# First group of a two-layer convolution kernel: load order, eight mixing banks, and who scales the weights

**Profiler page.** The page is one execution under the profiler, slowest core; times in us unless marked ns, Lnnn a source line. Parts: engine busy times, 40 slices in busy tenths (PEclk is TensorE's granted clock), DMA queues, the critical chain, the costliest instruction groups (busy, mean ns, idle before and its releaser), DMA issues. The chain is left out here.

```text
span 2553.6 us, 50874 instructions
## 1 busy us (share of the span) xinstructions
PE 2318.9 (91%) x19130; PEld 1538.9 (60%) x19130; DVE 1623.3 (64%) x2941; ACT 1523.6 (60%) x2824; POOL 336.3 (13%) x196
## 2 busy tenths in 40 slices
PE   2579999999999999969999999688878999999998
PEld 2346666666666666635666666488874655655554
DVE  6677777777777777737777777411113666666665
ACT  5756666666666665427777777311116666667664
POOL 5752222222222222100000000000000000000000
PEclk7789999999999999989999999898899999999999
DMA  7748576757576756326656666599975555555553
GB/s 280 267 171 282 206 245 206 244 206 251 208 250 208 254 198 223 128 93 205 200 195 195 205 203 204 197 375 377 377 259 199 190 195 201 188 190 205 188 187 123
DMA packets 257524, 560.44 MB, mean 219 GB/s; under 512 B 13776, under 2 KB 161744, under 8 KB 256208
## 3 DMA queue, kind: packets, MB, share of 16 engines
q1 hardware_dynamic: 248208, 509.96, 57.4%
q0 software_dynamic: 9152, 48.17, 5.3%
HBM read 386.74 MB, written 171.34 MB: 219 GB/s over the span
## 5 line engine op out<-in xcount | busy, mean ns | idle before, releaser
L744 PE MATMUL pc<-xh,wdh 128*128 128x392 f16 x1536 | 508.6, 331 | 13.9 <-issue 6.7
L744 PE MATMUL pc<-xl,wdh 128*128 128x392 f16 x1536 | 509.1, 331 | 0.0
L744 PE MATMUL pc<-xh,wdl 128*128 128x392 f16 x1536 | 507.9, 331 | 0.0
L689 PEld LDWEIGHTS pm<-bg,wr 128*128 128x128 f16 x6456 | 226.7, 99 | 88.6 <-issue 32.8
L689 PE MATMUL pm<-bg,wr 128*128 128x64 f16 x6456 | 236.7, 194 | 44.5 <-DVE pm L534 32.3
L1204 PE MATMUL pq<-dq,tz 128*128 128x224 f32 x1024 | 211.1, 372 | 58.2 <-issue 34.7
L1204 PEld LDWEIGHTS pq<-dq,tz 128*128 128x128 f32 x1024 | 205.6, 202 | 63.8 <-issue 36.9
L553 DVE SCALAR_TENSOR_TENSOR xg<-pc,xg 128x392 f32<-128x392 f32 x384 | 204.2, 559 | 52.9 <-PE pc L744 44.2
L527 DVE SCALAR_TENSOR_TENSOR wdl<-pm,wdh 128x512 f16<-128x512 f32 x192 | 131.7, 687 | 166.2 <-ACT sm L405 90.7
L330 POOL TENSOR_TENSOR xl<-xw,xh 128x1568 f16<-128x1568 f32 x64 | 189.4, 2960 | 210.7 <-ACT xh L447 210.5
L744 PEld LDWEIGHTS pc<-xh,wdl 128*128 128x128 f16 x1536 | 150.6, 98 | 107.7 <-issue 3.5
(11 more groups left out here) (159 smaller groups left out, 4230.1 us busy)
## 6 DMA issues: line engine op xcount, KB each, us to landing
wr<-wpair SPq DMA_DIRECT2D x252, 512.0 KB, 3.9
vd<-dt SPq DMA_DIRECT2D x32, 1024.0 KB, 6.2
tz<-gd SPq DMA_DIRECT2D x16, 2048.0 KB, 19.2
dq<-vd SPq DMA_DIRECT2D x8, 4096.0 KB, 25.8
od<-ot SPq DMA_DIRECT2D x8, 3584.0 KB, 22.2
hq<-hd SPq DMA_DIRECT2D x32, 896.0 KB, 4.7
wt<-od SPq DMA_DIRECT2D x32, 896.0 KB, 4.8
x1s<-xg POOLq DMA_DIRECT2D x64, 392.0 KB, 3.6
```

The costliest lines, as they stand in the source:

```text
L689: last = pe.matmul(dst, w[:, wk, jb * P:(jb + 1) * P], bg[:, gk].rearrange("p (b j) -> p b j", b=GS), start=(n == 0 and jb == 0), stop=(n ...
L744: last = pe.matmul(pc[k][:, 0:NT], wk[:, H, PH * cd + k, i, :], xk[:, i, c, k, dy:dy + IMG, :], start=(cd == 0 and wk is wdh and xk is xh) ...
```

**Starting point.**

- median of 3 runs: 2556.34 us (2555.19 to 2557.45)
- profiled execution: 2555.52 us, span 2553.6 us
- PE / VectorE / ScalarE / GpSimd busy: 91% / 64% / 60% / 13% of the span
- mean granted TensorE clock: 0.961
- mixing (L689) on PE, all groups: 236.7 us busy, 44.5 us idle before it
- low halves of the pixels on GpSimd (L330): 189.4 us busy, 2960 ns each
- PE busy in slices 1 to 3 of 40 (64 us each): 2, 5, 7 tenths

**Task.**

```python
def _L0_conv_ref(inputs, route_w, route_b, weight, bias):   # inputs (32, 256, 28, 28)
    se = inputs.reshape(b, c, -1).mean(axis=-1)
    gates = jax.nn.sigmoid(se @ route_w.T + route_b)        # (32, 8)
    w_dyn = (gates @ weight.T).reshape(b, C_OUT, c, K, K)   # weight (256*256*9, 8)
    def conv_one(xi, wi):
        return jax.lax.conv_general_dilated(xi[None], wi, window_strides=(1, 1),
                                            padding=[(1, 1), (1, 1)], ...)[0]
    out = jax.vmap(conv_one)(inputs, w_dyn)
    return out + bias.reshape(1, -1, 1, 1)
...
x = x + _L0_conv_ref(_gn(x), ...)
x = x + _L1_conv_ref(_gn(x), ...)
```

**Patch.**

- The four images are loaded first and the raw chunks after the routing weights; before, a chunk followed each image.
- The lead of the conversions (`LOOK`) is five chunks, not four.
- For odd chunks ScalarE scales the raw chunk in place and then makes the high half; GpSimd has only the subtraction left.
- The first 18 chunks are mixed into eight banks (`pm` and `pc`), and one counter `m_free` takes the place of four.
- In the first group the sums of three chunks are taken one chunk later by ScalarE and VectorE, and the high halves of the pixels two chunks later; the first chunks' conversions stand among the root, the scales and the gates.

```diff
-LOOK = 4
+LOOK = 5
...
+        def bank(g, H, m):
+            if isinstance(g, int) and g == 0 and not H:
+                return (pm + pc)[m % 8]
+            return pm[(NCH * H + m) % 4]
+        def freed(g, H, m):
+            return NCH * (2 * g + H) + 3 * (m // 3) + (1, 3, 2)[m % 3]
+        def had_bank(g, H, m):
             n = NCH * H + m
-            return n % 4, 2 * NCH // 4 * g + n // 4
+            if isinstance(g, int) and g == 0 and n < NCH + 4:
+                last = m - 8 if n < NCH else [k for k in range(NCH) if k % 8 == n % 4][-1]
+                return (0, 0, last) if last >= 0 else None
+            return (g, H, m - 4) if m >= 4 else (g, 0, NCH + m - 4) if H else (g - 1, 1, NCH + m - 4)
...
             for i in range(GS):
                 sp.dma_start(xg[:, i], image(i)).then_inc(x0_in[i], 16)
-                load_raw(i)
...
-            for r in range(GS, RING):
+            for r in range(RING):
                 load_raw(r)
...
             def raw_low(r):      # GpSimd
                 pool.wait_ge(hi_ok, r + 1)
-                pool.tensor_scalar(raw(r), raw(r), WS, None, ALU.mult).then_inc(lo_step, 1)
-                pool.wait_ge(lo_step, r // 2 + 1)
                 pool.tensor_tensor(pair(r)[:, 1], raw(r), pair(r)[:, 0], ALU.subtract).then_inc(lo_pool, 1)
...
             def raw_high(r):     # ScalarE
...
-                act.activation(pair(r)[:, 0], raw(r), ACT.Copy, scale=WS).then_inc(hi_ok, 1)
+                if r % 2:
+                    step(act.activation(raw(r), raw(r), ACT.Copy, scale=WS))
+                act.activation(pair(r)[:, 0], raw(r), ACT.Copy, scale=1.0 if r % 2 else WS).then_inc(hi_ok, 1)
...
-            for r in range(LOOK):
+            raw_high(0)
+            root(0)
+            for r in (1, 2):
                 raw_high(r)
-            root(0)
             gates(0)
+            for r in range(3, LOOK):
+                raw_high(r)
             for m in range(NCH):
                 for r in AHEAD[m]:
                     raw_high(r)
                 if m % 3 < 2:
                     taps_high(0, 0, m)
-                else:
-                    sums_high(0, 0, m // 3)
+                if m >= 3 and m % 3 == 0:
+                    sums_high(0, 0, m // 3 - 1)
+                if m >= 7 and m % 3 == 1 and m // 3 - 2 < 2 * CC:
+                    high(0, *divmod(m // 3 - 2, CC))
                 if m >= 4 and m % 3 == 1 and m // 3 - 1 < 2 * CC:
                     i, c = divmod(m // 3 - 1, CC)
                     normal(0, i, c)
-                if m >= 5 and m % 3 == 2 and m // 3 - 1 < 2 * CC:
-                    high(0, *divmod(m // 3 - 1, CC))
...
+            sums_high(0, 0, CC * 3 - 1)
...
-                if i % 2 and i < LOOK:      # VectorE, among the images' statistics
-                    raw_low(i - 1)
...
             variance(0)
+            raw_low(0)
             scales(0)
+            raw_low(2)
             gates(0)
+            raw_low(4)
...
-                if m >= 3 and m % 3 == 0:
+                taps_low(0, 0, m)
+                if m >= 3 and m % 3 == 1:
                     sums_low(0, 0, m // 3 - 1)
-                taps_low(0, 0, m)
...
-                need(pe, m_free[k], times)
+                if had_bank(g, H, m):
+                    pe.wait_ge(m_free, freed(*had_bank(g, H, m)))
```

More of the change, by code:

```diff
@@ L184, in routed_conv @@
         pstat, pgate = pc[1][:, 0:2 * GS * CC], pc[3][:, 0:GS]
-        small_in, lo_dve, lo_pool, hi_ok, bg_ok, lo_step = [sem("l0_" + n) for n in ("small_in", "lo_dve", "lo_pool", "hi_ok", "bg_ok", "lo_step")]
+        small_in, lo_dve, lo_pool, hi_ok, bg_ok = [sem("l0_" + n) for n in ("small_in", "lo_dve", "lo_pool", "hi_ok", "bg_ok")]
         raw_in, p_out = [sem(f"raw_in{k}") for k in range(RING)], [sem(f"p_out{k}") for k in range(RING)]
         w_in, x0_in, x_in = [[sem(f"{n}{k}") for k in range(4)] for n in ("wr_in", "x0_in", "xg_in")]
-        x1_out, m_free = [[sem(f"{n}{k}") for k in range(4)] for n in ("x1_out", "m_free")]
+        x1_out, m_free = [sem(f"x1_out{k}") for k in range(4)], sem("m_free")
         xs_in, xs_ok, st_ok, st_pe, st_free, sd_in, sd_ok, se_ok, gate_pe, gate_ok = [sem("l0_" + n) for n in (
@@ L233, in job, with by_image @@
             return PH * (2 * GS * g + GS * H + i)
-        def place(g, H, m):
-            n = NCH * H + m
-            return n % 4, 2 * NCH // 4 * g + n // 4
+        def bank(g, H, m):
[5 more added lines that the diff above has]
+        def had_bank(g, H, m):
+            n = NCH * H + m
+            if isinstance(g, int) and g == 0 and n < NCH + 4:
+                last = m - 8 if n < NCH else [k for k in range(NCH) if k % 8 == n % 4][-1]
+                return (0, 0, last) if last >= 0 else None
+            return (g, H, m - 4) if m >= 4 else (g, 0, NCH + m - 4) if H else (g - 1, 1, NCH + m - 4)
+        def by_image(tile):
+            return tile[:, :].rearrange("p (b m) -> p b m", b=GS)
         def group(g, H, cd):
@@ L278, in load_w @@
             def load_w(g, H, m):
-                slot, times = place(g, H, m)
+                slot = (NCH * H + m) % 4
                 if isinstance(g, int) and g == 1 and not H and m < 4:
@@ L393, in raw_high @@
                     act.wait_ge(mixed, LAST[r] + 1)
-                act.activation(pair(r)[:, 0], raw(r), ACT.Copy, scale=WS).then_inc(hi_ok, 1)
+                if r % 2:
+                    step(act.activation(raw(r), raw(r), ACT.Copy, scale=WS))
+                act.activation(pair(r)[:, 0], raw(r), ACT.Copy, scale=1.0 if r % 2 else WS).then_inc(hi_ok, 1)
             def taps_high(g, H, m):
                 cd, pos = divmod(m, 3)
-                bank, _ = place(g, H, m)
                 act.wait_ge(mixed, 2 * NCH * g + NCH * H + m + 1)
@@ L401, in taps_high @@
                     act.wait_ge(p_out[cd], 16 * SLOT.count(cd))
-                last = act.activation(wdh[:, H, PH * cd + 3 * pos], pm[bank][:, :].rearrange("p (b m) -> p b m", b=GS),
-                                      ACT.Copy, scale=1.0 / GSC)
+                last = act.activation(wdh[:, H, PH * cd + 3 * pos], by_image(bank(g, H, m)), ACT.Copy, scale=1.0 / GSC)
                 if pos == 0:
-                    last = act.activation(sm[:, :], pm[bank][:, :], ACT.Copy)
+                    need(act, m_free, freed(g, H, m) - 3)
+                    last = act.activation(sm[:, :], bank(g, H, m)[:, :], ACT.Copy)
                 last.then_inc(mix_hi, 1)
             def sums_high(g, H, cd):
-                first, times = place(g, H, 3 * cd)
-                act.wait_ge(m_free[first], times + 1)
+                act.wait_ge(m_free, freed(g, H, 3 * cd))
                 for k, m in ((1, 3 * cd + 2), (2, 3 * cd + 1)):
-                    bank, _ = place(g, H, m)
-                    act.activation(wdh[:, H, PH * cd + k], pm[bank][:, :].rearrange("p (b m) -> p b m", b=GS),
-                                   ACT.Copy, scale=0.5 / GSC).then_inc(mix_hi, 1)
+                    act.activation(wdh[:, H, PH * cd + k], by_image(bank(g, H, m)), ACT.Copy, scale=0.5 / GSC).then_inc(mix_hi, 1)
             def moments(dst, src, sync):
@@ L522, in taps_low @@
                 cd, pos = divmod(m, 3)
-                bank, times = place(g, H, m)
-                second = pm[place(g, H, 3 * cd + 1)[0]]
+                second = bank(g, H, 3 * cd + 1)
                 if pos < 2:
                     dve.wait_ge(mix_hi, PH * group(g, H, cd) + pos + 1)
-                    dve.scalar_tensor_tensor(wdl[:, H, PH * cd + 3 * pos], pm[bank][:, :].rearrange("p (b m) -> p b m", b=GS),
-                                             1.0 / GSC, wdh[:, H, PH * cd + 3 * pos], ALU.mult, ALU.subtract).then_inc(mix_lo, 1)
+                    dve.scalar_tensor_tensor(wdl[:, H, PH * cd + 3 * pos], by_image(bank(g, H, m)), 1.0 / GSC,
+                                             wdh[:, H, PH * cd + 3 * pos], ALU.mult, ALU.subtract).then_inc(mix_lo, 1)
                 if pos == 1:
@@ L532, in taps_low @@
                     dve.wait_ge(mixed, 2 * NCH * g + NCH * H + m + 1)
-                    dve.tensor_tensor(second[:, :], sm[:, :], pm[bank][:, :], ALU.subtract)
-                    dve.tensor_tensor(pm[bank][:, :], sm[:, :], pm[bank][:, :], ALU.add).then_inc(
-                        m_free[place(g, H, 3 * cd)[0]], 1)
+                    third = bank(g, H, m)
+                    dve.tensor_tensor(second[:, :], sm[:, :], third[:, :], ALU.subtract)
+                    dve.tensor_tensor(third[:, :], sm[:, :], third[:, :], ALU.add).then_inc(m_free, 1)
             def sums_low(g, H, cd):
                 for n, (k, m) in enumerate(((1, 3 * cd + 2), (2, 3 * cd + 1))):
-                    bank, _ = place(g, H, m)
                     dve.wait_ge(mix_hi, PH * group(g, H, cd) + n + 3)
-                    dve.scalar_tensor_tensor(wdl[:, H, PH * cd + k], pm[bank][:, :].rearrange("p (b m) -> p b m", b=GS),
```

(21 more changed lines are left out.)

**Effect.** Change in run time: -0.41%.

The changed kernel takes 2545.68 us (median of 5 runs, 2543.3 to 2546.69) against 2555.73 us of the kernel before in the same job: 10.05 us less, ratio 0.9959, 95% interval 0.9948 to 0.9971. The forecast was 2544 us.

A forecast was written before the change was run, and what follows sets the result against it. Until the first convolution no engine was taken as always busy; PE's waits for banks and GpSimd's scaling were the limits. 3 us (earlier first convolution) and 9 us (convolution phase) sum to 12 us, giving 2544 us, range 2532 to 2554 us.

The forecast's parts named there:

- The earlier start: Before the first mixing product: the last image's statistics end about 5 us sooner, and mixing starts near 23 us instead of 28.38.
- The first mixing: From mixing start to first convolution: bank and GpSimd limits removed, ScalarE nearly full; first convolution a net 2 to 4 us earlier.
- The convolution phase: 94 to 200 us: PE's waits for VectorE's bank release and GpSimd's low halves, about 19 us, shrink by 9 us.
- The named way to a slower kernel: ScalarE stalls, first convolution starts 8 us later, the phase gives back only 4 us: 2560 us; chance of slower 0.09.

**Why the total was right and its parts were not.**

**The main cause of the measured 10 us.** The first convolution phase, from the first product of the convolution to the fourth store of an image half, became 17.7 us shorter (100.2 to 82.5 us), and 4.3 us came from the earlier start; a longer first mixing (65.4 to 79.7 us) took 14.3 back, and some 2 us came behind. In the phase, most of the gain is GpSimd's relief from scaling the odd chunks (2.77 us each): with that scaling alone put back on GpSimd the phase took 93.8 us, 11.3 more, and the whole kernel 2571.01 us, 25 us more. Another 4.6 us of the phase go with the lead of five conversions: with the lead of four it took 87.1 us. The loss in the first mixing comes from the lead of five as well: with four, the first convolution came at 89.3 us and not at 103.8, and the kernel took 2537.73 us. These amounts, each measured by undoing one part alone, don't add up to the 10 us.

**The earlier start: right.** The prediction said that without weights between the images the statistics end 5 us sooner, and that mixing starts near 23 us. They ended at 14.09 us (18.29 before), 4.2 sooner, and mixing started at 24.05.

**The first mixing: wrong in sign.** The step said that eight banks and the missing scaling remove both limits, that ScalarE then is nearly full, and that the first convolution comes 2 to 4 us earlier, the earlier start included. It came 10 us later.
- The step that failed is the one that put nothing here for the longer lead and for loads that come late. SyncE's list holds the load of the next image half ahead of the ring's stores and loads, and its buffer is freed by ScalarE's statistics. With a lead of five ScalarE asks, soon after these statistics, for the very chunk that SyncE only then can load. ScalarE waited 13.4 us for loads, 12.1 of them for such chunks, and 0.7 before the change. When ScalarE issued four of these image loads itself, with the lead of five kept, the waits fell to 1.2 us, the first convolution came at 95.0 us and the kernel took 2535.02 us. Of the 14.5 us between the two leads this accounts for 8.8; the other 5.7 stay with the lead of five. VectorE's low half of one more chunk (2.95 us) ahead of the last sums is seen among them; no run separated the rest.
- ScalarE's work in this stretch was forecast to rise from 51 to 61 us. By busy time it rose from 46.1 to 60.4: the end is as forecast, but the start was read 5 us too high and the addition costed 4 us too low. Nor was it full: 60.4 of 79.7 us. With the lead of four it is 59.3 of 65.3 us, and there it is what the prediction described.
- The banks weren't a limit in the changed kernel. With four banks in the first mixing PE waited 55.5 us for them, and the first convolution came only 3.1 us later, the time within the interval. What eight banks are worth once the loads don't hold ScalarE up wasn't measured.
- The later high halves of the pixels, which the prediction left out of its sum, were worth 10.7 us of the start: with them back at the old steps ScalarE waited 16.8 us for VectorE's transformed pixels, and the kernel took 2557.42 us, as much as before the change.

**The convolution phase: right for the waits it named, half the size of the whole.** The step counted 9 of the 19 us of two waits of PE, for the bank release by VectorE's sums and for GpSimd's low halves. In PE's own rows they were 18.0 us (12.1 and 5.9) and fell by 9.2, to 8.2 and 0.6. That is the 9 us. The step put nothing for the rest. PE's other waits, for VectorE's copy of the next images' statistics (3.7 us) and for low halves that VectorE makes (2.2 and 1.5), fell from 7.4 to 0.7 us, so that PE's idle time went from 25.4 to 9.6 us. With the scaling put back on GpSimd, the wait for GpSimd's low halves (5.4 us) and that for the copy (4.0 us) both came back. And PE's busy time fell from 74.8 to 72.9 us for the same products, as the granted clock of the phase rose from 0.87 to 0.91 of full. After the 18.38 us wait before the phase, the convolution's first products follow each other every 0.33 us at a clock of 0.50 (1.2 GHz), and from 109.4 us on every 0.17 us at 1.00 (2.4 GHz).

**The sum.** 3 and 9 us were forecast, -10 (earlier start and longer mixing together) and 17.7 measured, and 2 behind: errors of 13 us one way and of 9 and 2 the other cancelled. The range held by that luck. The named way to a slower kernel, that ScalarE stalls behind later weight loads and the first convolution starts 8 us later, was in fact what happened to the start; what kept the time down is that the phase gave back 17.7 and not 4 us.

**What to carry to other kernels.**

When a lead is lengthened, follow the buffer's whole loop, through the queue's list too: any entry ahead of the load that waits for the same engine can turn the longer lead into a wait. Ask also whether the lead saves work or only moves it to the other side of a border: here the phase behind became 4.6 us shorter, but with the loop removed the fourth store came at 177.7 us with the lead of five and at 176.4 with four. A long wait of the busiest-looking pair (PE for GpSimd, PE for banks) says little until it is taken away or put back: here 25 and 55 us of such waits were worth 1 and 3 us of the first convolution's start, and 12.2 us less of ScalarE's waits for loads were worth 8.8.

**What the runs showed of the hardware that wasn't expected.**

Some of VectorE's instructions took longer while GpSimd worked. In the changed kernel, four transforms of pixels by VectorE (both inputs in SBUF, the on-chip memory) take 1.99 us in all when GpSimd is idle, and 5.73 us beside two subtractions of GpSimd:

```profile
69.82 1.99 DVE L578 TENSOR_TENSOR xw<-xf 128x392 f32<-128x392 f32 x4
...
81.77 2.12 POOL L362 TENSOR_TENSOR wdl<-wdh,wdl 128x1024 f16<-128x1024 f32 x1
81.94 5.73 DVE L578 TENSOR_TENSOR xw<-xf 128x392 f32<-128x392 f32 x4
...
83.94 2.36 POOL L362 TENSOR_TENSOR wr<-wr 128x1024 f16<-128x1024 f32 x1
```

The Trainium skill, page "SBUF — State Buffer", section "SBUF: two separate sides", says that such a VectorE instruction with two SBUF inputs and a GpSimd one take a shared pair of ports by an exclusive lock, so that one blocks fully. This trace agrees: 5.73 us is 1.99 and 3.74 more, less than the two subtractions' 4.48 us, and of these the first took 2.12 us and the second 2.36. So GpSimd's relief may also free VectorE; no run separated that share.
